# Where the spreads of B for states 1 and 3, and the step-size product, stand in TensorE's order of issue

## The chip, the cores and the metric

The kernel runs on one core of a Trainium2 chip. The core has TensorE (PE) for matrix products, with its weight loads shown apart (PEld), VectorE (DVE), ScalarE (ACT), GpSimd (POOL), SyncE (SP), which issues transfers here, and 16 DMA engines. The metric is the device time of one execution in microseconds (us); lower is better. L1168 and the like are lines of the kernel.

## The reference

The whole is a "macaron" block on x of 8 x 256 rows of 128: half a mixture-of-experts feed-forward, a Mamba block, and half the same feed-forward again. The change lies in the Mamba block:

```python
xz = x @ W_in.T
x_in, z = xz[..., :d], xz[..., d:]
gate = silu(conv(x_in) + b_conv) * z
delta = softplus(gate @ W_dt.T + b_dt)
BC = gate @ W_xproj.T
B_p, C_p = BC[..., :n], BC[..., n:]               # n = 16 states
delta_A = exp(delta * A)                          # one per state
delta_B_x = delta * B_p * gate                    # one per state
h = a * h + bx                                    # a scan over 256 steps
y = einsum('lbdn,bln->bld', hs, C_p) + x_res      # sum over the 16 states
```

Behind it stand a layer norm and the product with W_out. The batch and the steps are put side by side: 2048 rows of 128 channels.

## The kernel before

The 2048 rows are cut into 4 groups (q = 0 to 3) of 512 columns: two sequences of 256 steps. Channels lie on the partitions. In each group the 16 states (n = 0 to 15) go by one after another, each as a tile of 128 x 512, and each engine has its own instruction list, written out by hand and run in order; semaphores join the lists.

For one state, these steps follow each other:

1. ScalarE makes the decay exp(delta x A) (`decay`, L842), three states ahead of its loop step (`ACT_LAG`). Even states go to a PSUM bank, odd ones to SBUF.
2. The input of the scan is B x delta x gate. For the plain states (0, 1, 2, 3, 4, 6, 8, 10, 12, 14) TensorE spreads B's row over the partitions by a product with a selecting matrix (`spread_b`, L1168), and VectorE multiplies the spread row by the input (`b_times_input`, L1622). For the turned states (5, 7, 9, 11, 13, 15) ScalarE scales a transposed input (`scale_u`, L852) and TensorE transposes it back (`turn_scaled`, L1175).
3. VectorE scans (`scan`, L1639).
4. GpSimd multiplies by C's row (`step`, L617); the rows of C come by DMA, eight ahead.
5. TensorE adds the result up over the states, with an identity matrix, in a PSUM bank (`sum_states`, L1195).

The spreads of even states go to one PSUM bank (0), which is free once VectorE has read the one before. Odd inputs, turned or plain, go to two banks (2 and 3) by turns, and VectorE writes the product of plain states 1 and 3 back into the same bank; such a bank is free once the scan of two odd states before is through. So the spread of state 1 of the next group waits for scan 13, that of state 3 for scan 15. Counters of plain states keep the spreads in the order 0, 1, 2, 3, 4.

TensorE's list in a group is: sum n, then `prepare(q, n)`, then `feed(q, n)`. `feed` works at odd n: it fills the odd bank for state n + 4 and spreads the even state n + 5. From n = 11 on these reach into the next group. `prepare` makes the next group ready by way of the other summing bank: at n = 2 the product with W_xproj (L1118), at n = 5 the step-size product with W_dt (L1122) and four transposes of B (L1142), at n = 12 four transposes of U = delta x gate (`turn_u`, L1149). ScalarE turns the step-size product into delta by an absolute value (L800, step 8), a relu (L803), an exp and a log, GpSimd adds two parts (L594, step 11) and multiplies the next group's gate by delta (L598, step 12). The transposes of U and VectorE's first product of the next group wait for that. GpSimd's and VectorE's lists run groups 1 and 2 in a hardware loop; TensorE's and ScalarE's are written out.

Of the kernel before, what the change touches and what calls it, by code (L numbers as in the profile page):

```python
# [54 lines left out]
N = 16  # L55
# [10 lines left out]
PE_BC_AT, ACT_HI_AT, DVE_LO_AT, PE_DT_AT = 2, 5, 7, 5  # L66
# [19 lines left out]
B_LAG, TURN_LAG, ACT_LAG = 5, 4, 3  # L86
# [32 lines left out]
def plain_before(q, n):  # L119

    return q * len(PLAIN) + sum(m < n for m in PLAIN)
# [7 lines left out]
def side(n):  # L129

    return n // 2 % 2
# [7 lines left out]
def past(value):  # L139

    return not isinstance(value, int) or value > 0
# [35 lines left out]
def macaron_block(nc, x_in, experts_in, consts_in, vectors_in, mats_in, out):  # L177
    with ExitStack() as ctx:
# [214 lines left out]
        def next_bank(q):  # L393

            if isinstance(q, int):
                return ps[:, 7 - (q + 1) % 2, :]
            return ps[:, bass.ds(q * -1 + 8, 1), :].rearrange("p o t -> p (o t)")
# [556 lines left out]
        def _(pe):  # L954
# [142 lines left out]
            def mamba():  # L1097
# [19 lines left out]
                def through_w_bc(q, bank):  # L1117
                    pe.matmul(bank[0:BCR], mats[:, M_BC:M_BC + BCR], gate[:, group_cols(q)],  # L1118
                              start=True, stop=True).then_inc(bc_made, 1)

                def through_w_dt(q, bank):
                    pe.matmul(bank, mats[:, M_DT:M_DT + D], gate[:, group_cols(q)],  # L1122
                              start=True, stop=True).then_inc(dt_made, 1)
# [16 lines left out]
                def turned_b(q, bank):  # L1140
                    for c in range(GC):
                        m = pe.matmul(bank[:, c * N:(c + 1) * N], bc[0:BC_ROWS, q * GT + c * P:q * GT + (c + 1) * P],  # L1142
                                      sel_r[0:BC_ROWS, 0:N], start=True, stop=True)
                    m.then_inc(bt_made, 1)

                def turn_u(q):
                    pe.wait_ge(dg_ready, q + 1)
                    for c in range(GC):
                        t = pe.transpose(ps[:, PREP_BANK, c * P:(c + 1) * P], gate[:, q * GT + c * P:q * GT + (c + 1) * P], ident)  # L1149
                    t.then_inc(u_turned, 1)  # L1150
# [9 lines left out]
                def spread_b(q, n, bank=B_BANK):  # L1160
                    if n % 2 == 0:
                        read = plain_before(q, n) - (n - 1 in PLAIN)
                        if past(read):
                            pe.wait_ge(bx_ready, read)
                    else:
                        if past(q * N + n - 3):
                            pe.wait_ge(h_ready, q * N + n - 3)
                    pe.matmul(ps[:, bank, :], sel_r[0:BC_ROWS, n:n + 1].to_broadcast([BC_ROWS, P]),  # L1168
                              bc[0:BC_ROWS, bass.ds(q * GT, GT)], start=True, stop=True).then_inc(b_spread, 1)

                def turn_scaled(q, n):
                    pe.wait_ge(scaled_ready, turned_before(q, n) + 1)
                    pe.wait_ge(h_ready, q * N + n - 3)
                    for c in range(GC):
                        t = pe.transpose(ps[:, S_BANK + side(n), c * P:(c + 1) * P], scaled[:, side(n), c, :], ident)  # L1175
                    t.then_inc(scaled_turned, 1)

                def fill_odd(q, n):
                    if n in TURNED:
                        turn_scaled(q, n)  # L1180
                    else:
                        spread_b(q, n, S_BANK + side(n))

                def feed(q, n):
                    if n % 2:
                        fill_odd(q + (n + TURN_LAG) // N, (n + TURN_LAG) % N)
                        spread_b(q + (n + B_LAG) // N, (n + B_LAG) % N)

                def sum_states(q, n, first):
                    k = q * N + n  # L1190
                    pe.wait_ge(hc_ready, k + 1)
                    if n == 0 and not first:

                        pe.wait_ge(h_ready, (q - 1) * N + Y_AFTER + 2)
                    pe.matmul(y_bank(q), ident, hc[:, n % 4, :], start=(n == 0), stop=(n == N - 1)  # L1195
                              ).then_inc(hc_summed, 1)

                def prepare(q, n):
                    if n == PE_BC_AT:
                        if isinstance(q, int) and q == 0:  # L1200
                            pe.wait_ge(dt_read, 1)
                        else:
                            pe.wait_ge(yT_ready, q)
                        pe.wait_ge(gate_ready, GROUPS)
                        through_w_bc(q + 1, next_bank(q))
                    if n == PE_DT_AT:
                        pe.wait_ge(bc_ready, q + 2)
                        pe.wait_ge(c_copied, q + 2)
                        pe.wait_ge(gate_ready, GROUPS)
                        through_w_dt(q + 1, next_bank(q))  # L1210
                        pe.wait_ge(u_copied, q + 1)
                        turned_b(q + 1, ps[:, PREP_BANK, :])
                    if n == PE_U_AT:
                        pe.wait_ge(bt_copied, q + 2)
                        turn_u(q + 1)
# [16 lines left out]
                pe.wait_ge(gate_ready, GROUPS)  # L1232
                for n in range(N):
                    sum_states(0, n, True)
                    prepare(0, n)
                    feed(0, n)
                for q in range(1, GROUPS - 1):
                    for n in range(N):
                        sum_states(q, n, False)
                        prepare(q, n)  # L1240
                        feed(q, n)

                def y_rows(q):

# [73 lines left out]
            onehot(0)  # L1318
            ffn(0)
            mamba()  # L1320
            prefix(1)
            keep_clock(10)
# [457 lines left out]
```

## Time and profile before

| | us |
|---|---|
| median of 3 runs | 431.57 |
| lowest, highest | 430.73, 434.93 |
| the profiled execution | 432.42 |
| its span | 430.6 |
| TensorE busy | 391.0 |
| VectorE busy | 294.9 |
| GpSimd busy | 276.5 |
| ScalarE busy | 237.2 |

The span reaches from the first to the last instruction of the profiled execution; its own time holds 1.8 us more around it. The four groups of the Mamba stretch lie between about 165 and 281 us of the span; feed-forward stages stand before and after. TensorE's busy time is made up of overlapping matmuls, whose ends are modelled. A granted clock of 1.00 is 2.4 GHz, 0.50 is 1.2 GHz.

### The profile page before, as it was taken

What the parts mean: (1) busy time and instruction counts of PE and PEld (TensorE: products, weight loads), DVE (VectorE), ACT (ScalarE), POOL (GpSimd) and SP (SyncE); (2) the same over time, 40 slices, a digit from 0 to 9 for tenths busy, and PEclk for the clock granted to TensorE, in tenths of its full rate; (3) what the DMA queues carried; (4) which work ended last, traced back from release to release, by engine and by line L of the source; (5) the groups of instructions that cost most, each with busy time, mean ns of one, the idle gap of its engine ahead of it and who ended that gap; (6) DMA issues with size and microseconds to landing.
All of it is one profiled execution on the core that took longest, in us unless ns stands there. A gap on an engine that the chain in (4) does not pass through costs nothing.

```text
span 430.6 us, 10184 instructions
## 1 busy us (share of the span) xinstructions
PE 391.0 (91%) x2668; PEld 306.7 (71%) x2669; DVE 294.9 (68%) x774; ACT 237.2 (55%) x626; POOL 276.5 (64%) x271
## 2 busy tenths in 40 slices
PE   8679999999999799999989989993799999999990
PEld 6349999999999344443533435672499999999990
DVE  4765655555556968979879979889655555555564
ACT  3635444444444459975958958139454444444430
POOL 2147777777734213896888879767477767777341
PEclk9869999999999999998999999998899999999996
DMA  7953111111233006644454545001221111112125
GB/s 255 382 194 91 51 47 43 51 49 45 45 119 93 19 0 191 202 146 145 149 146 144 162 141 153 2 2 49 68 57 46 51 43 46 46 44 43 43 101 195
DMA packets 21598, 41.97 MB, mean 97 GB/s; under 512 B 4605, under 2 KB 6148, under 8 KB 21312
## 3 DMA queue, kind: packets, MB, share of 16 engines
q1 hardware_dynamic: 16576, 32.29, 23.4%
q0 software_dynamic: 4992, 9.32, 7.9%
q8 instruction: 13, 0.21, 0.2%
q14 instruction: 17, 0.14, 0.1%
HBM read 34.12 MB, written 8.39 MB: 99 GB/s over the span
## 4 chain that ended last, share of the span: by engine, by line
PE 66%; DVE 10%; issue 8%; POOL 7%; DMA 4%; ACT 3%; POOLq 0%; DVEq 0%; SPq 0%; ACTq 0%
PE ps L1034 32%; PE ps L1059 15%; PE ps L1195 6%; POOL shared L617 5%; PE ps L1029 2%; PE ps L1104 2%; DMA xg<-xn_rows,get_i 1%; PE ps L1168 1%; DVE ring_space L1639 1%; DMA gate<-expert_rows 1%; PE ps L1175 1%; PE ps L958 1%; POOL xn L594 1%; PE ps L984 1%; DVE x L1556 1%
## 5 line engine op out<-in xcount | busy, mean ns | idle before, releaser
L1034 PE MATMUL ps<-xT,w_now 128*128 128x128 f32 x1248 | 152.6, 275 | 0.9 <-ACT xT L717 0.7
L1034 PEld LDWEIGHTS ps<-xT,w_now 128*128 128x128 f32 x1248 | 145.8, 192 | 1.7 <-ACT xT L717 1.1
L1515 DVE TENSOR_TENSOR hidden<-ps,hidden 128x256 f32<-128x256 f32 x156 | 59.0, 420 | 84.8 <-PE ps L1034 84.7
L565 POOL DMA_INDIRECT expert_rows<-ysb,put_i x78 | 80.3, 1030 | 48.2 <-DVE ysb L1523 25.7
L734 ACT ACTIVATE hidden<-ps 128x256 f32<-128x256 f32 x156 | 51.3, 381 | 105.7 <-PE ps L1034 105.6
L557 POOL DMA_INDIRECT xg<-xn_rows,get_i x78 | 80.6, 1033 | 41.9 <-issue 15.2
L1059 PE MATMUL ps<-w_down,hidden 128*128 x624 | 82.0, 275 | 0.0
L617 POOL TENSOR_TENSOR shared<-ring_space,w_now 128x512 f32<-128x512 f32 x48 | 60.5, 1270 | 29.4 <-DVE ring_space L1639 15.1
L1059 PEld LDWEIGHTS ps<-w_down,hidden 128*128 128x128 f32 x624 | 75.7, 192 | 0.0
L1195 PE MATMUL ps<-shared,consts 128*128 128x512 f32 x128 | 67.6, 633 | 6.1 <-POOL shared L617 6.0
L727 ACT COPY w_now<-w_gate_up 128x512 f32 x78 | 48.1, 620 | 6.4 <-issue 6.4
L1195 PEld LDWEIGHTS ps<-shared,consts 128*128 128x128 f32 x128 | 20.7, 190 | 28.1 <-POOL shared L617 18.8
L1639 DVE TENSOR_TENSOR_SCAN ring_space<-ps,ring_space 128x512 f32<-128x512 f32 x32 | 38.4, 1200 | 0.0
L1639 DVE TENSOR_TENSOR_SCAN ring_space<-sb_decay,ps 128x512 f32<-128x512 f32 x31 | 37.4, 1207 | 0.3 <-PE ps L1175 0.3
L1507 DVE COPY w_now<-w_gate_up 128x512 f32 x78 | 35.0, 450 | 3.4 <-issue 3.1
L852 ACT ACTIVATE scaled<-ut,bt 128x128 f32<-128x128 f32 x96 | 30.4, 387 | 0.1
L842 ACT ACTIVATE ps<-xn,neg_a 128x510 f32<-128x510 f32 x32 | 21.9, 685 | 14.8 <-DVE ring_space L1639 13.4
L1523 DVE COPY ysb<-ps 128x128 f32<-128x128 f32 x70 | 20.4, 292 | 12.5 <-PE ps L1059 6.1
L1622 DVE TENSOR_TENSOR ring_space<-ps,gate 128x512 f32<-128x512 f32 x33 | 22.3, 677 | 5.4 <-PE ps L1168 4.6
L958 PE MATMUL ps<-ones_b 128*128 128x512 bf16 x76 | 22.9, 461 | 2.5 <-POOL xnT L506 1.4
L1029 PE MATMUL ps<-consts,xg 128*128 128x128 f32 x78 | 21.4, 274 | 3.1 <-DMA xg<-xn_rows,get_i 3.1
L842 ACT ACTIVATE sb_decay<-xn,neg_a 128x510 f32<-128x510 f32 x32 | 22.7, 710 | 2.2 <-DVE ring_space L1639 2.2
(197 smaller groups left out, 423.3 us busy)
## 6 DMA issues: line engine op xcount, KB each, us to landing
w_now<-c_rows SPq DMA_DIRECT2D x48, 256.0 KB, 3.3
w_gate_up<-in_experts SPq DMA_DIRECT2D x8, 512.0 KB, 8.9
shared<-c_rows SPq DMA_DIRECT2D x16, 256.0 KB, 3.6
xn_rows<-xn SPq DMA_DIRECT2D x8, 256.0 KB, 4.3
w_down<-in_experts SPq DMA_DIRECT2D x1, 2048.0 KB, 11.9
ring_space<-expert_rows SPq DMA_DIRECT2D x2, 1024.0 KB, 5.0
xg<-xn_rows,get_i POOLq DMA_INDIRECT x78, 2.7
expert_rows<-ysb,put_i POOLq DMA_INDIRECT x78, 2.3
```

The lines of the kernel that those rows point to most:

```text
L557: pool.indirect_dma_start(out=xg[:, r, :], out_offset=None, in_=xn_dram[l], in_offset=bass.IndirectOffsetOnAxis(ap=get_i[:, t:t + 1].bitca ...
L565: pool.indirect_dma_start(out=y_dram[l], in_=ysb[:, t % RING, :], in_offset=None, out_offset=bass.IndirectOffsetOnAxis(ap=put_i[:, t:t + 1 ...
L617: pool.tensor_tensor(hc[:, n % 4, :], hs[:, n % 4, :], c_row[n % C_RING], ALU.mult).then_inc(hc_ready, 1)
L727: nc.scalar.copy(w_now[:, slot % W_SLOTS, 0:F], flat_gate_up[:, bass.ds(at, F)]).then_inc(w_gate_ready, 1)
L734: nc.scalar.activation(gelu[:, slot % 2, half], ps[:, GATE_BANK[slot % 2], half], ACT.Gelu).then_inc(gelu_done, 1)
L842: nc.scalar.activation(to.rearrange("p (b t) -> p b t", b=2)[:, :, 1:L], from_delta, ACT.Exp, scale=neg_a[:, n:n + 1]).then_inc(sb_decay_r ...
L1034: m = pe.matmul(ps[:, bank, f * P:(f + 1) * P], w_now[:, slot % W_SLOTS, first + f * P:first + (f + 1) * P], xT[:, slot % X_SLOTS, :], sta ...
L1059: m = pe.matmul(ps[:, RESULT_BANK[slot % 2], 0:D], hact[:, slot % H_SLOTS, f * P:(f + 1) * P], flat_down[:, bass.ds(expert + f * D, D)], s ...
L1195: pe.matmul(y_bank(q), ident, hc[:, n % 4, :], start=(n == 0), stop=(n == N - 1)).then_inc(hc_summed, 1)
L1507: dve.tensor_copy(w_now[:, slot % W_SLOTS, F:GU], flat_gate_up[:, bass.ds(at + F, F)]).then_inc(w_up_ready, 1)
L1515: dve.tensor_tensor(hact[:, slot % H_SLOTS, half], ps[:, UP_BANK[slot % 2], half], gelu[:, slot % 2, half], ALU.mult).then_inc(hact_done, 1)
L1639: dve.tensor_tensor_scan(hs[:, n % 4, :], kept, added, 0.0, ALU.mult, ALU.add).then_inc(h_ready, 1)
```

## The change

Two things in TensorE's order of issue, and nothing else. Its waits stay as they are, each in front of its own instruction.

First, `feed` no longer fills the odd bank of the next group by the fixed distance of four. The spread of state 1 of the next group moves from n = 13 to n = 11, behind the spread of state 0; the spread of state 3 moves from n = 15 to n = 13, behind the spread of state 2. So state 1 stands ahead of sum 12 and state 3 ahead of sum 14. Second, at n = 5 `feed` (fill of state 9, spread of state 10) goes ahead of `prepare` (step-size product, transposes of B). The last group has no next one and stays as it was.

```diff
                 def feed(q, n):
-                    if n % 2:
-                        fill_odd(q + (n + TURN_LAG) // N, (n + TURN_LAG) % N)
-                        spread_b(q + (n + B_LAG) // N, (n + B_LAG) % N)
+                    if n % 2 == 0:
+                        return
+                    if n + TURN_LAG < N:
+                        fill_odd(q, n + TURN_LAG)
+                    spread_b(q + (n + B_LAG) // N, (n + B_LAG) % N)
+                    if N - 5 <= n < N - 1:
+
+                        fill_odd(q + 1, n + TURN_LAG + 2 - N)
...
                 for n in range(N):
                     sum_states(0, n, True)
-                    prepare(0, n)
-                    feed(0, n)
+                    if n == PE_DT_AT:
+                        feed(0, n)
+                        prepare(0, n)
+                    else:
+                        prepare(0, n)
+                        feed(0, n)
```

The loop over groups 1 and 2 is changed in the same way. `PE_DT_AT` is 5.

## Rows read from the trace of the kernel before

**Rows 1.** Waits of the Mamba stretch: who for whom, us in all, times, longest.
```profile
DVE ps L1622 <- PE ps L1168: 6.6, 4, 2.3
...
DVE ring_space L1622 <- PE ps L1168: 4.6, 7, 0.8
```

**Rows 2.** Timeline, VectorE: start, length, engine, line, operands; idle before, releaser.
```profile
193.46 0.70 DVE L1622 TENSOR_TENSOR ps<-ps,gate 128x512 f32<-128x512 f32 x1 [2.26 <-PE ps L1168]
...
195.29 0.66 DVE L1622 TENSOR_TENSOR ring_space<-ps,gate 128x512 f32<-128x512 f32 x1
...
222.89 0.70 DVE L1622 TENSOR_TENSOR ps<-ps,gate 128x512 f32<-128x512 f32 x1 [1.99 <-PE ps L1168]
...
224.63 0.67 DVE L1622 TENSOR_TENSOR ring_space<-ps,gate 128x512 f32<-128x512 f32 x1
...
244.66 1.21 DVE L1639 TENSOR_TENSOR_SCAN ring_space<-sb_decay,ps 128x512 f32<-128x512 f32 x1
...
250.96 0.70 DVE L1622 TENSOR_TENSOR ps<-ps,gate 128x512 f32<-128x512 f32 x1 [1.87 <-PE ps L1168]
...
252.69 0.67 DVE L1622 TENSOR_TENSOR ring_space<-ps,gate 128x512 f32<-128x512 f32 x1
```

**Rows 3.** Timeline of TensorE at the third change of group.
```profile
246.11 0.49 PE L1168 MATMUL ps<-bc,sel_r 64*128 64x512 f32 x1
...
246.91 1.13 PE L1195 MATMUL ps<-shared,consts 128*128 128x512 f32 x2 [0.31 <-POOL shared L617]
...
248.23 0.63 PE L1149 MATMUL ps<-consts,gate 128*128 128x128 f32 x4 [0.19 <-POOL gate L598]
...
249.36 1.12 PE L1195 MATMUL ps<-shared,consts 128*128 128x512 f32 x2 [0.51 <-POOL shared L617]
...
250.42 0.73 PE L1168 MATMUL ps<-bc,sel_r 64*128 64x512 f32 x2
```

**Rows 4.** Timeline of GpSimd at the same change.
```profile
246.82 1.26 POOL L598 TENSOR_TENSOR gate<-gate,xn  x1
...
248.05 1.26 POOL L617 TENSOR_TENSOR shared<-ring_space,w_now 128x512 f32<-128x512 f32 x1
...
249.27 2.49 POOL L617 TENSOR_TENSOR shared<-ring_space,shared 128x512 f32<-128x512 f32 x2
...
252.85 1.28 POOL L617 TENSOR_TENSOR shared<-ring_space,w_now 128x512 f32<-128x512 f32 x1 [1.09 <-DVE ring_space L1639]
```

**Rows 5.** Stretches: length, busy (instructions) per engine, TensorE clock, DMA share, GB/s.
```profile
core 0: us, PE busy (x) PEld busy (x) DVE busy (x) ACT busy (x) POOL busy (x), PEclk, DMA share, GB/s
...
199.00:200.00 1.00, 1.00 (x2) 0.23 (x1) 1.00 (x3) 1.00 (x3) 1.00 (x1) 0.50 0.40 150
...
224.80:253.00 28.20, 26.18 (x80) 11.31 (x79) 25.41 (x29) 21.81 (x49) 23.80 (x20) 1.00 0.54 151
...
240.00:244.00 4.00, 4.00 (x16) 2.14 (x15) 4.00 (x5) 4.00 (x12) 3.39 (x3) 1.00 0.62 159
```

**Rows 6.** Timeline of TensorE around step 5 of the second whole group.
```profile
235.63 1.10 PE L1122 MATMUL ps<-gate,mats 128*128 128x512 f32 x2
...
237.19 0.65 PE L1175 MATMUL ps<-consts,scaled 128*128 128x128 f32 x4
...
237.78 0.50 PE L1168 MATMUL ps<-bc,sel_r 64*128 64x512 f32 x1
...
240.56 0.50 PE L1168 MATMUL ps<-bc,sel_r 64*128 64x512 f32 x1
```

**Rows 7.** Chain that ended last: GpSimd's queue at its loop's end.
```profile
248.20 0.04 POOLq L623
```

**Rows 8.** Timelines of ScalarE (first) and VectorE (others) around step 5.
```profile
237.72 0.69 ACT L800 ACTIVATE hidden<-ps,vectors 128x512 f32<-128x512 f32 x1
...
238.40 0.69 DVE L1622 TENSOR_TENSOR ring_space<-ps,gate 128x512 f32<-128x512 f32 x1 [0.62 <-PE ps L1168]
...
241.25 0.67 DVE L1622 TENSOR_TENSOR ring_space<-ps,gate 128x512 f32<-128x512 f32 x1
```

**Rows 9.** Timeline of TensorE, sum 1 of the first whole group.
```profile
198.56 1.87 PE L1195 MATMUL ps<-shared,consts 128*128 128x512 f32 x2 [0.46 <-POOL shared L617]
```

More of the change, by code:

```diff
@@ L1239, in mamba @@
                         sum_states(q, n, False)
-                        prepare(q, n)
-                        feed(q, n)
+                        if n == PE_DT_AT:
+                            feed(q, n)
+                            prepare(q, n)
+                        else:
+                            prepare(q, n)
+                            feed(q, n)
                 def y_rows(q):
```

## The prediction

> **What bounds the kernel now.** I first asked the list of waits of the Mamba stretch who stands still for whom [rows 1]. VectorE's largest wait there is its product of B and input (L1622) waiting for the spread of B on TensorE (L1168): 6.6 us in four waits where the product is written back into PSUM, and 4.6 us in seven where it goes to SBUF. Only plain states 1 and 3 are written back into PSUM, so the first sum is nearly all one place: state 1 of a new group. The timeline of VectorE then shows it three times, once per change of group [rows 2]: the product of state 1 starts after idle times of 2.26, 1.99 and 1.87 us, together 6.12 us.
>
> The timelines of TensorE and GpSimd around the third change say why [rows 3, 4]. TensorE runs in order: spread of state 0 (246.11), sum 12 (246.91), the transposes of U (248.23), sum 13 (249.36) and only then the spreads of states 1 and 2 (250.42). Sum 12 needs GpSimd's product 12, the transposes need GpSimd's gate product (246.82 to 248.08), sum 13 needs its product 13 (248.05 to 249.32). The spread of state 1 needs none of these. Its own condition, scan 13 of the old group, was met at 245.87 [rows 2], 4.5 us before it ran. VectorE waits for GpSimd by way of TensorE's order of issue.
>
> Inside a group the bound is another one. The table of stretches shows TensorE without idle time in the middle of a group (4.00 of 4.00 us), and over a whole group it is busy 26.18 of 28.20 us, VectorE 25.41, GpSimd 23.80, ScalarE 21.81 [rows 5]. The stretch before and the feed-forward stretch behind are not touched; what ends Mamba earlier starts all behind it earlier.
>
> **Part 1, the spreads of states 1 and 3.** Nothing is added or removed: three spreads of state 1 and three of state 3 change place. State 1 goes from behind sum 13 to behind the spread of state 0; state 3 from behind sum 15 to behind the spread of state 2, ahead of sum 14.
>
> State 1: TensorE gets there when the spread of state 0 is through, at about 246.11 + 0.43 = 246.54, where 0.43 is what the first of the two spreads at 250.42 leaves between its start and the next matmul (0.73 for two that overlap, 0.50 for one alone: [rows 3, 6]; I take the mean of bounds 0.36 and 0.50). Scan 13 ended 0.67 us before, so it doesn't wait. It ends near 247.0, and sum 12 starts there instead of at 246.91. The 0.1 us is hidden: the transposes behind sum 12 wait for the gate product until 248.23, and sum 13 stays tied to GpSimd's product 13. Without that cover it would cost 3 x 0.43 = 1.3 us.
>
> VectorE then runs the product of state 1 and scan 0 inside its idle time. What it meets next is the product of state 2, which needs the spread of state 2. That one now stands directly behind sum 13, at 250.42, where state 1 stood; so the product of state 2 starts where that of state 1 started. The gain is the distance between the two starts [rows 2]: 195.29 - 193.46 = 1.83, 224.63 - 222.89 = 1.74 and 252.69 - 250.96 = 1.73, together 5.30 us. These distances are the product (0.6) and scan 0 (1.13) themselves, and both fit in the idle times of 1.87 to 2.26.
>
> State 3: it now runs at about 250.85, where state 2 ran, so sum 14 doesn't move; its own condition, scan 15, stands ahead of the product of state 0 in VectorE's order, and that product ended 1.87 us before 250.96 [rows 2]. The spread of state 4 behind sum 15 comes 0.43 us earlier.
>
> Does the rest follow? GpSimd's product 0 of the new group started at 252.85, waiting for scan 0 [rows 4]. It can now start at 251.76, when products 14 and 15 are through: 1.09 earlier, not 1.73. Product 1 follows at 253.0; by product 2 or 3 GpSimd, at 1.27 us a state, has caught up with scans that start 1.73 earlier. TensorE makes up likewise: sum 0 gains about 1 us, sum 3, from which TensorE is full, the whole 1.7. What is late next is VectorE's product of state 2 behind product 13, sum 13 and one spread, with some 0.2 to 0.5 us of idle time left.
>
> A small debit: the first instruction of VectorE's loop body is the product of state 1, so the jump back, hidden now, comes into the open once. GpSimd's loop instruction is a row of 0.04 us [rows 7]; between 0 and 0.1, I take 0.1. Part 1: 5.30 - 0.1 = 5.2 us.
>
> **Part 2, the feeding of step 5 ahead of the step-size product.** Now TensorE does product (235.63), B transposes, fill of state 9 (237.19), spread of state 10 (237.78) [rows 6]. Turned round, spread and fill come 237.19 - 235.63 = 1.56 us earlier and the product (237.78 - 237.19) + 0.50 = 1.09 later at most. VectorE's idle 0.62 before the product of state 10 [rows 8] goes; with the like in the other two groups some 3 x 0.62 = 1.9 us. But the next spread, of state 12, stays at 240.56 [rows 6], since TensorE is full and its total in this stretch is the same. At 0.62 from spread to product (237.78 to 238.40), VectorE can start state 12 at 241.18, where it now starts at 241.25 [rows 8]: 0.07 of the 0.62 is kept, the rest becomes a wait at state 12.
> The cost side: ScalarE's reading of the product starts at 237.72, directly behind its own decay [rows 8]; the product ended at 235.63 + 1.10 = 236.73 and will end about 237.82. That is a wait of at most 0.1 us. ScalarE works in order, so its next decay would wait too, but it leads VectorE there by three states. The bounds are -1.9 us (all idle time kept as gain) and +3.3 us (1.09 three times, on the path); the row nearest is 241.18 against 241.25, so I take 0.
>
> **The clock.** In the first whole group TensorE's granted clock stood at 0.50, the lower of its two levels, 1.2 GHz [rows 5]; the neighbouring stretches show it from about 198.8 to 202.2. The sum of state 1 that was under way took 1.87 us [rows 9], where sum 13 of a later group took 1.12 [rows 3]. From one product of state 1 to the next that group lasted 222.89 - 193.46 = 29.43 us, the group behind it 250.96 - 222.89 = 28.07 [rows 2]; they do the same work, so the fall cost 1.36. Just ahead of it TensorE had idled 0.46 us before sum 1 [rows 9] and about as long before sum 0. The new order fills most of this, since these sums no longer wait for a late scan 0 and 1. So I count the 1.36 as a likely gain, but not a sure one: in the group behind, like idle times stood at the same sums and the clock didn't fall.
> The Trainium skill (TensorE: Matmul & The Clock Gate, Part 1) says that the throttled clock is the default and that activity releases it. By that rule a fuller TensorE doesn't fall here, and the 1.36 us goes; the second group, with the same gaps and no fall, shows that it isn't these gaps alone.
>
> **The sum.** The profiled execution took 432.42 us with a span of 430.6; it lies 0.85 above the median of 431.57. 432.42 - 5.2 - 1.36 = 425.86, so **425.9**. Against the median alone the two ends would be 431.57 - 6.56 = 425.0, if every run had the fall, and 431.57 - 5.2 = 426.4, if those near the median had none; 425.9 lies between them. I take 1% as what a measurement can tell from no change, that is 427.25 us.
>
> **Rivals.**
> *The clock falls all the same* at a change of group: 432.42 - 5.2 = 427.2. For it: idle times of 0.2 and 0.5 us ahead of the U transposes and sum 13 stay.
> *TensorE is full and gives little back.* For it: 26.18 busy of 28.20 [rows 5] leaves 2.0 us per group, hardly more than the 1.73 I want back. If only the idle time ahead of sums 0 and 1 can be had, about 2 x 0.46 per group, the gain is 2.8: 429.6. Against it: the idle times ahead of sums 12 and 13 and in the transposes' place add up to the rest. The Trainium skill (Perfetto Trace Analysis, Identifying Performance Opportunities) says that a kernel generally gets faster through its most-contended engine. No work of TensorE goes away here, so by that rule no more than its idle 2.0 us per group is to be had; the row gives the 2.0.
> *Part 2 keeps its idle time as well:* 425.9 - 1.9 = 424.0. Against it speaks the spread of state 12.
> *Slower: the line behind the spread of state 1.* TensorE stops at it if scan 13 isn't through, and sum 12, the U transposes, sum 13 and the spread of state 2 stop behind it. Its place is 246.54, its cover 0.67 us. Sum 13 has another 0.6 before it moves (idle 0.19 and 0.51 less the 0.1 used above: [rows 3]). From there each us is lost at each of three changes; at 0.67 + 0.6 + 1.73 = 3.0 us of lateness the gain is used up, and one more us makes 432.4 + 3 = 435.4. It needs VectorE to fall far behind TensorE just there, and nothing shows that.
>
> **How the numbers follow.** Chances: forecast 0.50, the clock falls 0.20, TensorE full 0.15, part 2 gains 0.10, slower 0.05. The range reaches from 424.0 to 429.6, which also takes in most of the bounds of part 2. Faster than 427.25: nearly all of the first, half of the second, all of the fourth, 0.66; slower by over 1%: 0.05; the rest, 0.29, lies between.
>
> **What would show it.** Right: the spread of state 1 ahead of sum 12 and no wait for it; VectorE's idle time before the product of state 1 gone, one of 0.2 to 0.5 before state 2; scan 0 of the new group ending before GpSimd's product 15; changes of group 1.7 apart from the old ones, the same to the end. For part 2: no idle time before state 10, a new one before state 12, and ScalarE's reading without a wait. Wrong it would be if TensorE stood idle before the spread of state 1, or if the idle time came back as waits for the spreads of states 6 to 14, or if a stretch at the lower clock stood in one of the new groups.

## The result, and the profile after the change

The changed kernel took 427.13 us (median of 4 executions) against 432.88 of the kernel before (median of 4): ratio 0.9869, 95% interval 0.9827 to 0.9910. One execution of the changed kernel took 1354 us; it is in that median and not in the ratio, and the median of the other three (426.06 to 427.35) is 426.91. The forecast was 425.9 in a range of 424.0 to 429.6; the time lies nearer to the rival in which the clock falls all the same, 427.2. The profiled execution of the changed kernel took 427.35 us with a span of 425.5; before it was 432.42 and 430.6.

VectorE's timeline after the change, for the three changes of group (columns as in [rows 2]; L1635 was L1622, the scan L1652 was L1639):

```profile
194.20 0.69 DVE L1635 TENSOR_TENSOR ring_space<-ps,gate 128x512 f32<-128x512 f32 x1 [0.41 <-PE ps L1168]
194.81 1.21 DVE L1652 TENSOR_TENSOR_SCAN ring_space<-sb_decay,ps 128x512 f32<-128x512 f32 x1
...
217.94 0.69 DVE L1635 TENSOR_TENSOR ring_space<-ps,gate 128x512 f32<-128x512 f32 x1 [0.32 <-POOL gate L598]
218.60 0.70 DVE L1635 TENSOR_TENSOR ps<-ps,gate 128x512 f32<-128x512 f32 x1
...
220.58 0.69 DVE L1635 TENSOR_TENSOR ring_space<-ps,gate 128x512 f32<-128x512 f32 x1 [0.16 <-PE ps L1168]
221.19 1.21 DVE L1652 TENSOR_TENSOR_SCAN ring_space<-sb_decay,ps 128x512 f32<-128x512 f32 x1
...
244.31 0.69 DVE L1635 TENSOR_TENSOR ring_space<-ps,gate 128x512 f32<-128x512 f32 x1 [0.32 <-POOL gate L598]
244.92 0.69 DVE L1635 TENSOR_TENSOR ps<-ps,gate 128x512 f32<-128x512 f32 x1
245.51 1.21 DVE L1652 TENSOR_TENSOR_SCAN ring_space<-ps,ring_space 128x512 f32<-128x512 f32 x1
246.87 0.69 DVE L1635 TENSOR_TENSOR ring_space<-ps,gate 128x512 f32<-128x512 f32 x1
247.48 1.21 DVE L1652 TENSOR_TENSOR_SCAN ring_space<-sb_decay,ps 128x512 f32<-128x512 f32 x1
```

The product of state 1 (the row written back into `ps`, 244.92) follows that of state 0 without idle time, where it had waited 1.87 to 2.26 us. What is left is a short wait ahead of state 2: 0.41 us at the first change, 0.16 at the second, and 0.15 at the third, where no releaser is marked (245.51 + 1.21 to 246.87).

TensorE at the third change, and GpSimd beside it (columns as in [rows 3, 4]; the sum L1200 was L1195):

```profile
242.05 0.73 PE L1168 MATMUL ps<-bc,sel_r 64*128 64x512 f32 x2
242.82 1.12 PE L1200 MATMUL ps<-shared,consts 128*128 128x512 f32 x2
244.14 0.63 PE L1149 MATMUL ps<-consts,gate 128*128 128x128 f32 x4 [0.19 <-POOL gate L598]
245.28 1.13 PE L1200 MATMUL ps<-shared,consts 128*128 128x512 f32 x2 [0.51 <-POOL shared L617]
246.33 0.73 PE L1168 MATMUL ps<-bc,sel_r 64*128 64x512 f32 x2
```

```profile
243.96 1.26 POOL L617 TENSOR_TENSOR shared<-ring_space,w_now 128x512 f32<-128x512 f32 x1
245.19 2.50 POOL L617 TENSOR_TENSOR shared<-ring_space,shared 128x512 f32<-128x512 f32 x2
247.65 2.49 POOL L617 TENSOR_TENSOR shared<-ring_space,w_now 128x512 f32<-128x512 f32 x2
```

The two spreads, states 0 and 1, stand together (242.05, x2) ahead of sum 12, and the idle times behind them, 0.19 and 0.51, are the same as before. GpSimd goes from product 15 of the old group to product 0 of the new one (247.65) without the 1.09 us of [rows 4].

To see where the time goes I take the start of scan 1 in each of the four groups (a VectorE row of the scan) and the distances between them. Two fixed points more: the product with W_out and the first expert product of the second feed-forward, both on TensorE.

| | before | after | gained so far |
|---|---|---|---|
| first scan 1 | 164.71 | 165.48 | -0.77 |
| second | 195.87 | 194.81 | 1.06 |
| third | 225.21 | 221.19 | 4.02 |
| fourth | 253.28 | 247.48 | 5.80 |
| product with W_out starts | 284.60 | 278.80 | 5.80 |
| its length | 3.82 | 5.44 | |
| first expert product | 309.93 | 305.16 | 4.77 |
| span | 430.6 | 425.5 | 5.1 |

The distances shrink by 1.83, 2.96 and 1.78 us. The middle one holds the clock fall of [rows 5, 9], which the trace after doesn't have in any group. All traces here have stretches at the lower level in the first 36 us, somewhere between 288 and 306 behind Mamba, and near the end. What I call a fall from here on is one beside these. The trace after has it under the product with W_out:

```profile
core 0: us, PE busy (x) PEld busy (x) DVE busy (x) ACT busy (x) POOL busy (x), PEclk, DMA share, GB/s
194.20:220.58 26.38, 25.58 (x79) 11.32 (x78) 25.35 (x28) 21.52 (x49) 23.63 (x20) 1.00 0.50 160
220.58:246.87 26.29, 25.51 (x79) 11.33 (x78) 25.29 (x29) 21.75 (x49) 23.56 (x20) 1.00 0.50 161
...
278.00:280.00 2.00, 2.00 (x17) 2.00 (x17) 1.72 (x11) 0.00 (x0) 1.60 (x2) 0.87 0.00 0
280.00:282.00 2.00, 2.00 (x12) 2.00 (x11) 1.56 (x6) 1.14 (x4) 0.62 (x2) 0.50 0.04 12
282.00:284.00 2.00, 2.00 (x16) 2.00 (x16) 1.80 (x7) 1.69 (x7) 1.56 (x2) 0.77 0.00 0
```

The first two lines are whole groups between two products of state 2, at full clock. TensorE is busy 25.51 of 26.29 us. The like stretch before, from product of state 2 to product of state 2 in the second whole group (the one of [rows 5] is 0.14 us longer), was:

```profile
224.63:252.69 28.06, 26.04 (x79) 11.31 (x78) 25.27 (x29) 21.67 (x48) 23.65 (x19) 1.00 0.54 151
```

So TensorE's idle time in a group fell from 2.02 to 0.78 us. The last three lines of the table after show the lower level (0.50, 1.2 GHz) at 280 to 282, with TensorE busy all the time, as it had been in every stretch of 2 us from 266 on. The 32 matmuls with W_out took 5.44 instead of 3.82 us there (start and length; after, then before):

```profile
278.80 5.44 PE L1265 MATMUL ps<-out_w,gate 128*128 128x128 f32 x32
...
284.60 3.82 PE L1252 MATMUL ps<-out_w,gate 128*128 128x128 f32 x32
```

Step 5 of the second whole group, TensorE, ScalarE and VectorE (as in [rows 6, 8]):

```profile
231.61 0.60 PE L1175 MATMUL ps<-consts,scaled 128*128 128x128 f32 x4
232.14 0.49 PE L1168 MATMUL ps<-bc,sel_r 64*128 64x512 f32 x1
232.56 1.12 PE L1122 MATMUL ps<-gate,mats 128*128 128x512 f32 x2
...
236.50 0.50 PE L1168 MATMUL ps<-bc,sel_r 64*128 64x512 f32 x1
```

```profile
232.97 0.70 ACT L842 ACTIVATE sb_decay<-xn,neg_a 128x510 f32<-128x510 f32 x1
233.72 0.69 ACT L800 ACTIVATE hidden<-ps,vectors 128x512 f32<-128x512 f32 x1
```

```profile
233.69 0.65 DVE L1635 TENSOR_TENSOR ring_space<-ps,gate 128x512 f32<-128x512 f32 x1
...
237.13 0.69 DVE L1635 TENSOR_TENSOR ring_space<-ps,gate 128x512 f32<-128x512 f32 x1 [0.54 <-PE ps L1168]
```

The fill and the spread of state 10 stand ahead of the step-size product (232.56). VectorE's product of state 10 (233.69) has no idle time left; that of state 12 (237.13), which had none [rows 8], now waits 0.54 us for the spread at 236.50. ScalarE reads the step-size product 0.05 us after its own decay (232.97 + 0.70 = 233.67, start 233.72).

### The profile page after: what moved, and what is told of

Its sections match the earlier page's. It is cut to its first block, busy times and chain, and to the rows that moved or that the text cites. A ratio compares the mean times of both kernels' runs of the same rounds, so it can differ in the third digit from the quotient of the medians.

```text
span 425.5 us, 10184 instructions
## 1 busy us (share of the span) xinstructions
PE 389.3 (91%) x2668; PEld 307.1 (72%) x2669; DVE 294.4 (69%) x774; ACT 237.5 (56%) x626; POOL 277.0 (65%) x271
## 4 chain that ended last, share of the span: by engine, by line
PE 76%; ACT 6%; DVE 5%; POOL 5%; issue 4%; DMA 3%; SPq 0%; POOLq 0%; DVEq 0%; ACTq 0%
PE ps L1034 32%; PE ps L1059 16%; PE ps L1200 13%; PE ps L1168 3%; POOL shared L617 3%; PE ps L1029 2%; PE ps L1175 2%; PE ps L1104 2%; DMA xg<-xn_rows,get_i 1%; PE ps L958 1%; DVE x L1569 1%; ACT xn L667 1%; DMA ring_space<-expert_rows 1%; POOL x L545 1%; PE ps L984 1%
## 5 line engine op out<-in xcount | busy, mean ns | idle before, releaser
L1200 PE MATMUL ps<-shared,consts 128*128 128x512 f32 x128 | 66.3, 626 | 2.6 <-POOL shared L617 2.4
L1652 DVE TENSOR_TENSOR_SCAN ring_space<-ps,ring_space 128x512 f32<-128x512 f32 x32 | 38.3, 1198 | 0.0
L1200 PEld LDWEIGHTS ps<-shared,consts 128*128 128x128 f32 x128 | 20.5, 189 | 23.7 <-POOL shared L617 15.1
L1652 DVE TENSOR_TENSOR_SCAN ring_space<-sb_decay,ps 128x512 f32<-128x512 f32 x31 | 37.4, 1205 | 0.3 <-PE ps L1175 0.3
L1635 DVE TENSOR_TENSOR ring_space<-ps,gate 128x512 f32<-128x512 f32 x33 | 22.2, 676 | 5.0 <-PE ps L1168 4.0
```

Of the source, the lines that this page charges most:

```text
L1652: dve.tensor_tensor_scan(hs[:, n % 4, :], kept, added, 0.0, ALU.mult, ALU.add).then_inc(h_ready, 1)
```

## The experiments

One scale serves all runs: the distances between the starts of scan 1, from each trace. They belong to the groups alone, while the whole time also takes in what differs in the stretches ahead of and behind them. Where an expectation gives 24.2 or 22.3 for a first distance, it is counted from scan 3 of the first group; from scan 1 that is 31.2 or 29.3. The last column is scan 1 to scan 15 of the last group.

| kernel | first scan 1 | distances | last group | clock fall in a group |
|---|---|---|---|---|
| before | 164.71 | 31.16, 29.34, 28.07 | 22.89 | at 199 |
| before, second trace | 166.92 | 31.16, 28.21, 28.08 | 22.91 | none |
| after | 165.48 | 29.33, 26.38, 26.29 | 22.89 | none |
| after, second trace | 165.78 | 29.34, 26.36, 26.30 | 22.91 | none |
| after, third trace | 167.85 | 29.33, 26.38, 26.27 | 22.91 | none |
| part 1 alone | 164.68 | 29.32, 26.44, 26.35 | 22.90 | none |
| part 2 alone | 165.70 | 31.17, 28.10, 27.97 | 22.90 | none |
| state 1 alone | 165.64 | 29.35, 27.03, 26.94 | 23.65 | none |
| spread of state 1 at step 9 | 165.58 | 30.61, 28.96, 27.63 | 22.90 | at 219 |
| half sums | 165.45 | 28.90, 25.74, 25.63 | 22.91 | none |
| state 2 early | 166.46 | 28.80, 26.21, 26.05 | 22.50 | none |
| state 2 early, second trace | 165.41 | 28.81, 26.22, 26.03 | 22.49 | none |
| after, more filler ahead of Mamba | 164.70 | 29.32, 26.37, 26.27 | 22.90 | none |

Traces of the same code agree within 0.03 us in every distance without a fall; that is the scale's grain.

### Part 1 alone

The step-size product goes back ahead of the feeding of its step; the spreads of states 1 and 3 stay as changed (in both places where the order was turned).

```diff
-                    if n == PE_DT_AT:
+                    if False:
                         feed(0, n)
                         prepare(0, n)
```

> Only the spreads of states 1 and 3 are moved; at step 5 the step-size product stands ahead of the feeding, as before. My theory (the first part is the whole gain): from scan 1 of a group to scan 1 of the next 22.3, 26.3 and 26.3 us, as in the changed kernel (before: 24.2, 29.3 and 28.1), VectorE again idle some 0.6 us ahead of the product of state 10 and not ahead of state 12, and 426 to 428 us. Rival (the second part carries some of it): each distance 0.3 to 0.6 us longer than in the changed kernel, and 428 to 429 us.

Measured: 428.11 us (median of 4) against 432.55 before on the same chip, ratio 0.9875 (0.9806 to 0.9943). The distances are those of the changed kernel plus 0.06 us in the second and the third. VectorE's product of state 10 in the second and the third group (start, length, idle time):

```profile
207.19 0.69 DVE L1635 TENSOR_TENSOR ring_space<-ps,gate 128x512 f32<-128x512 f32 x1 [0.62 <-PE ps L1168]
...
233.62 0.69 DVE L1635 TENSOR_TENSOR ring_space<-ps,gate 128x512 f32<-128x512 f32 x1 [0.62 <-PE ps L1168]
```

The wait of 0.62 at state 10 is there again, and none at state 12. So part 1 carries the gain; part 2 adds 0.06 us a group. The expectation's 426 to 428 us was missed by 0.1, its distances were not.

### Part 2 alone

`feed` as in the kernel before; only the order at step 5 is turned.

```diff
-                    if n % 2 == 0:
-                        return
-                    if n + TURN_LAG < N:
-                        fill_odd(q, n + TURN_LAG)
...
+                    if n % 2:
+                        fill_odd(q + (n + TURN_LAG) // N, (n + TURN_LAG) % N)
+                        spread_b(q + (n + B_LAG) // N, (n + B_LAG) % N)
```

> Only the order at step 5 is turned round; the spreads of states 1 and 3 stand where they stood before. My theory (TensorE is full there, so the idle time only moves): VectorE idle ahead of state 12 in place of state 10, the distances from scan 1 to scan 1 within 0.1 us of those of before (24.2, 28.1 where the clock holds or 29.4 where it falls, and 28.1), and 430.5 to 433.5 us. Rival (the idle time is kept as gain): each distance some 0.6 us shorter, 1.9 us in all.

Measured: 432.16 us (median of 10) against 432.55 (13), ratio 0.9973 (0.9935 to 1.0012): no difference that this measurement can tell. VectorE in the second group, states 12 and, at the change, 1:

```profile
212.80 0.69 DVE L1630 TENSOR_TENSOR ring_space<-ps,gate 128x512 f32<-128x512 f32 x1 [0.54 <-PE ps L1168]
...
222.65 0.70 DVE L1630 TENSOR_TENSOR ps<-ps,gate 128x512 f32<-128x512 f32 x1 [1.99 <-PE ps L1168]
```

The wait has gone from state 10 to state 12, and the 1.99 us at state 1 stay. Against the second trace of the kernel before the distances are 0.11 shorter in the second and the third group (28.10 and 27.97 against 28.21 and 28.08).

### State 1 alone

Part 2 and the move of state 1 stay; the spread of state 3 goes back behind sum 15.

```diff
+                    if n == N - 1:
+                        fill_odd(q + 1, 3)
                     spread_b(q + (n + B_LAG) // N, (n + B_LAG) % N)
-                    if N - 5 <= n < N - 1:
-
-                        fill_odd(q + 1, n + TURN_LAG + 2 - N)
+                    if n == N - 5:
+                        fill_odd(q + 1, 1)
```

> The changed kernel, but the spread of state 3 stands behind sum 15 again; state 1 stays ahead of sum 12. My theory: state 1 carries the gain, and state 3 is needed for the last part of it: VectorE waits some 0.5 us for the spread of state 3 at each change of group, distances from scan 1 to scan 1 of 22.3, 26.8 and 26.8 us, and 427.5 to 429 us. Rival (state 3 has no part): 22.3, 26.3 and 26.3 us and no wait at state 3. Second rival (state 1 alone gives nothing, the wait moves to state 3): a wait of 1.7 us at state 3 and the distances of before.

Measured: 429.18 us (one run). At the second change VectorE waits ahead of state 2 as in the changed kernel, and now ahead of state 3 too:

```profile
221.41 0.69 DVE L1636 TENSOR_TENSOR ring_space<-ps,gate 128x512 f32<-128x512 f32 x1 [0.17 <-PE ps L1168]
...
223.78 0.70 DVE L1636 TENSOR_TENSOR ps<-ps,gate 128x512 f32<-128x512 f32 x1 [0.55 <-PE ps L1168]
```

State 3 lies behind scan 1, so its wait at a change shows in the distance that begins there. The loss against the changed kernel is 0.65 us in the second and the third distance and 0.76 in the last group (23.65 against 22.89). So of the gain of some 1.8 at a change, 0.65 to 0.76 is kept only because state 3 moves too.

### The changed kernel and the kernel before once more

Nothing is edited in these three: a second and a third trace of the changed kernel and a second one of the kernel before.

> The changed kernel once more, for the clock of TensorE. My theory: in the groups the clock holds, since the idle times ahead of sums 0 and 1 are filled: no stretch at the lower level between 165 and 275 us. The product with W_out behind Mamba, 5.4 us at the lower level in the changed kernel's first trace and 3.8 before: if the fall there belongs to the thin products ahead of it, it returns (5.4 us again); if it is chance of the moment, it is as likely gone (3.8 us, and the run 0.7 to 1.6 us shorter).

> The kernel before once more, for TensorE's clock. If the fall to the lower level in the first whole group belongs to its idle times ahead of sums 0 and 1, it is there again and that group's distance from scan 1 to scan 1 is 29.3 us; if it is chance, 28.1 us, and a stretch of some 3.4 us at the lower level stands somewhere else, as it did with the second part alone (at 310 us) and with the first part alone (at 305 us).

> The changed kernel, timed in more rounds beside the kernel before and the next version on one chip. From the distances of the traces so far (82.0 us for three changes of group against 87.4 of the kernel before in its second trace) I expect 5.4 us less than before, a ratio near 0.9875, and 426.5 to 427.5 us. For the clock: 5.4 us for the product with W_out if the fall there belongs to this kernel's order, 3.8 if it is chance.

Measured: the changed kernel 427.08 us (one run) and 427.71 (median of 6, on another chip) against 433.4 there (11), ratio 0.9864 (0.9826 to 0.9902), where 426.5 to 427.5 were expected; the kernel before 433.44 (one run). Stretches of the second trace of the kernel before, the place of the fall in the first trace and the place of one in this:

```profile
198.00:200.00 2.00, 1.39 (x4) 0.48 (x3) 2.00 (x4) 2.00 (x6) 1.68 (x2) 1.00 0.32 84
200.00:202.00 2.00, 1.54 (x6) 0.69 (x6) 2.00 (x3) 1.08 (x4) 1.56 (x2) 1.00 0.39 134
...
312.00:314.00 2.00, 2.00 (x11) 2.00 (x11) 0.00 (x0) 1.77 (x6) 1.63 (x2) 0.50 0.22 66
```

The same code, with idle times of 2.27, 1.99 and 1.87 us ahead of state 1 as in the first trace, ran at full clock through all its groups. The fall came at 312. In the third trace of the changed kernel it is neither in a group nor at W_out:

```profile
280.00:282.00 2.00, 2.00 (x19) 2.00 (x19) 1.86 (x13) 0.00 (x0) 1.48 (x2) 1.00 0.00 0
...
308.00:310.00 2.00, 2.00 (x11) 2.00 (x11) 0.47 (x2) 1.57 (x5) 1.39 (x3) 0.50 0.11 33
```

Its product with W_out took 3.82 us, in the second trace 5.45. So the place of the fall differs between executions of the same code. Of the thirteen traces of the table, two have a fall in a group, two at W_out and nine somewhere from 302 to 316 (one of these beside the one in its group); one has none in these places. It seems to keep its price there: from the first expert product to the end it is 120.54 to 122.43 us in the nine and 119.11 to 120.67 in the other four. Between the two undisturbed sets of distances the change is worth 1.83, 1.83 and 1.79 us, together 5.45 (87.45 against 82.00).

### The spread of state 1 another pair earlier

To test the slower rival, the spreads of states 0 and 1 go to step 9, and with them everything that stands behind them in TensorE's list.

```diff
-                    spread_b(q + (n + B_LAG) // N, (n + B_LAG) % N)
-                    if N - 5 <= n < N - 1:
-
-                        fill_odd(q + 1, n + TURN_LAG + 2 - N)
+                    if n != N - 5:
+                        spread_b(q + (n + B_LAG) // N, (n + B_LAG) % N)
+                    if n == N - 7:
+                        spread_b(q + 1, 0)
+                        fill_odd(q + 1, 1)
+                    if n == N - 3:
+                        fill_odd(q + 1, 3)
```

> The changed kernel, with the spreads of states 0 and 1 of the next group pulled further ahead, behind the feeding of step 9, so that TensorE reaches them before their conditions are met. It tests the rival that the change could lose by the line behind a waiting spread. That rival's mechanism: TensorE stands some 2 us at the spread of state 1 until scan 13 is through, sums 10 and 11 and the fill of state 15 stop behind it, scan 15 comes 1.9 us later and the next group 1.3 us: distances from scan 1 to scan 1 of 30.6, 27.7 and 27.6 us (changed kernel 29.3, 26.4, 26.3) and about 431 us. If such a line costs nothing since TensorE's later work makes up for it: the distances of the changed kernel and 427 us.

Measured: 432.11 us (one run) against 432.95 before on that chip. TensorE at the third change, and the scan of VectorE behind it:

```profile
244.66 0.49 PE L1168 MATMUL ps<-bc,sel_r 64*128 64x512 f32 x1 [0.92 <-DVE ring_space L1638]
245.79 0.49 PE L1168 MATMUL ps<-bc,sel_r 64*128 64x512 f32 x1 [0.64 <-DVE ring_space L1655]
246.21 1.98 PE L1203 MATMUL ps<-shared,consts 128*128 128x512 f32 x4
248.03 0.60 PE L1175 MATMUL ps<-consts,scaled 128*128 128x128 f32 x4
```

```profile
248.75 1.22 DVE L1655 TENSOR_TENSOR_SCAN ring_space<-sb_decay,ps 128x512 f32<-128x512 f32 x1 [1.91 <-PE ps L1175]
```

TensorE stands 0.92 us for the read of the even bank ahead of the spread of state 0 and 0.64 for the scan ahead of that of state 1. Behind both stand two sums and a fill of the old group (248.03), and VectorE's scan of that fill waits 1.91. The price is 1.28 and 1.34 us a change without a fall (30.61 against 29.33, 27.63 against 26.29); the second distance has a fall of its own and is left out (28.96). The line of the slower rival exists, then, and the change stays clear of it. How much of the price belongs to the spread of state 0 and how much to that of state 1, this run doesn't part.

### Half of the sums

To see whether TensorE is the bound inside a group now, the sums of states 4 to 11 in the first three groups run over half of the columns.

```diff
+                    width = GT // 2 if 4 <= n < 12 and not (isinstance(q, int) and q == GROUPS - 1) else GT
-                    pe.matmul(y_bank(q), ident, hc[:, n % 4, :], ...
+                    pe.matmul(y_bank(q)[:, 0:width], ident, hc[:, n % 4, 0:width], ...
```

> The changed kernel, but in the first three groups the sums of states 4 to 11 add only the first half of the columns, so TensorE has 8 x 0.45 = 3.6 us less work in a group; the second half of these sums is left out. My theory (after the change TensorE is the bound inside a group): distances from scan 1 to scan 1 fall from 26.3 to 25.4 to 25.8 us, where VectorE's own 25.5 us of work is next, its waits ahead of state 12 vanish, and the run gets 2 to 2.5 us shorter. Rival (scans, GpSimd's product and its steps for delta are the bound already): 26.1 to 26.4 us.

Measured: 425.01 us (one run). Two whole groups, between products of state 2:

```profile
193.74:219.48 25.74, 23.44 (x79) 10.91 (x78) 25.24 (x29) 21.48 (x49) 23.64 (x20) 1.00 0.50 165
219.48:245.10 25.62, 23.34 (x79) 10.92 (x78) 25.18 (x28) 21.66 (x49) 23.53 (x20) 1.00 0.55 164
```

TensorE's busy time falls by 2.1 us a group (3.6 were expected) and the distance by 0.64 to 0.66, and the wait at state 12 is gone. TensorE was the bound inside a group, but VectorE, busy 25.24 of 25.74, stands right behind it.

### The spread of state 2 ahead of sum 13

The wait of 0.16 to 0.41 us ahead of state 2 suggests a next step: its spread goes directly behind the U transposes. A routing step that stands in the last group begins at state 3 instead of 4.

```diff
-ROWS_FROM, ROWS_STEPS = 4, 8
+ROWS_FROM, ROWS_STEPS = 3, 8
...
                     if n % 2 == 0:
+                        if n == PE_U_AT:
+                            spread_b(q + 1, 2)
                         return
...
-                    spread_b(q + (n + B_LAG) // N, (n + B_LAG) % N)
+                    if n != N - 3:
+                        spread_b(q + (n + B_LAG) // N, (n + B_LAG) % N)
```

> The changed kernel with two moves into idle times that its trace still shows on TensorE: the spread of state 2 of the next group goes ahead of sum 13 (behind the transposes of U), and in the last group the thin products with the old rows begin at step 3 in place of step 4, where TensorE waits 0.87 us. If TensorE is full else: distances from scan 1 to scan 1 0.15 to 0.4 us shorter (29.0, 26.2, 26.1) and the last group from scan 1 to scan 15 22.4 in place of 22.9 us, 0.8 to 1.3 us in all. If the idle times only move on: 29.3, 26.4, 26.3 and 22.9.

> The version with the spread of state 2 ahead of sum 13 and the thin products from step 3 on, beside the changed kernel on one chip. By its distances (28.8, 26.2, 26.05 and 22.5 us against 29.3, 26.4, 26.3 and 22.9) it should be 1.35 us shorter than the changed kernel, some 425.5 us; if the times don't show that, the gain of the groups is taken back behind them.

Measured: 425.5 us (median of 4) against 432.95, ratio 0.9824 (0.9741 to 0.9907); and 424.22 (median of 6) against 433.4 before and 427.71 of the changed kernel on the same chip, ratio to before 0.9793 (0.9750 to 0.9836). TensorE at the third change, in the second of these runs:

```profile
243.38 0.63 PE L1149 MATMUL ps<-consts,gate 128*128 128x128 f32 x4 [0.19 <-POOL gate L598]
244.29 0.50 PE L1168 MATMUL ps<-bc,sel_r 64*128 64x512 f32 x1 [0.29 <-DVE ring_space L1638]
244.72 1.12 PE L1203 MATMUL ps<-shared,consts 128*128 128x512 f32 x2
```

The spread (244.29) waits 0.29 us for the read of the even bank, in time in which TensorE stood idle ahead of sum 13 anyway. It is the fastest version, but not by the 3.5 us between the medians. In the profiled pair the distances give 0.92 (81.06 against 81.98) and the last group 0.42, together 1.34. Another 2.44 is the start of the first scan 1 (165.41 against 167.85), ahead of all that the edit touches: the granted clock of the changed kernel's trace is low at 10 to 17 us of the span as well, that of the other only from 22 us on. I count 1.3 us for the edit; that the rest of the difference of medians is such starts is likely, but not shown.

### More filler ahead of Mamba

To shift the groups against the place of the fall, the filler matmuls ahead of Mamba's first transposes go from 4 to 12.

```diff
-                keep_clock(4)
+                keep_clock(12)
```

> The changed kernel with eight idle bf16 matmuls more on TensorE ahead of Mamba's first transposes, which moves all of Mamba by about 1.4 us and changes nothing in it. If the fall of the clock during the product with W_out belongs to the work around it, the product takes 5.4 us again; if it hangs on the moment at which that work comes, it takes 3.8 us, and a stretch at the lower level stands elsewhere. The run itself 428 to 429 us.

Measured: 424.33 us (one run), distances as in the changed kernel. The shift didn't come: the first scan 1 starts at 164.70. The trace of part 1 alone, at the lower clock in the same places of the first 30 us, has it at 164.68, so the filler found room in idle time. As a test of the clock it is inconclusive. But it is a run of the same groups with no fall between 30 and 290 us and W_out in 3.82 us, and none from 302 to 316 either.

## Why the prediction was right, and where it wasn't

**The bound.** Right: VectorE waited for GpSimd by way of TensorE's order. With the spread of state 1 ahead of sum 12 its idle time is gone, though sum 13 still waits 0.51 us for GpSimd.

**State 1.** Forecast 1.83, 1.74 and 1.73; measured 1.83, 1.83 and 1.79. TensorE doesn't stand before the spread of state 1 (242.05, x2, no wait), and nothing behind it came later. The debit for VectorE's jump back was put at 0.1; from the product of state 0 to that of state 1 it is 0.66 us at the second change, where the jump lies, and 0.61 at the third, so 0.05 shows. The idle time left ahead of state 2 was put at 0.2 to 0.5; it is 0.15 to 0.41. Against the forecast sum of 5.2 stand 5.45, of which part 2 is 0.06 to 0.11 in two groups.

**State 3.** The prediction followed its place and gave it no sum of its own. Its move carries 0.65 to 0.76 us of the gain at each change: what state 1 frees is late again one odd state on, if state 3 stays behind.

**Part 2.** Right: forecast 0, with 0.07 kept and the wait moved to state 12; measured 0.06 to 0.11 a group and 0.53 to 0.55 us at state 12. ScalarE waits 0.05, forecast at most 0.1.

**TensorE full.** As a limit on the gain this rival fell: the whole 5.4 came. Inside a group it holds: the half sums gave 0.64 a group. The Trainium skill (Perfetto Trace Analysis, Identifying Performance Opportunities) says that a kernel generally gets faster through its most-contended engine. The half sums agree with it; the change itself took no work off TensorE and still shortened a group from 28.06 to 26.29 us, 1.24 of it out of idle time (2.02 to 0.78) and 0.53 out of busy time (26.04 to 25.51), whose ends are modelled.

**The clock, the step that failed.** The prediction counted the 1.36 us of the fall as a likely gain, since the new order fills the idle time ahead of sums 0 and 1. That cause is not shown. For it: both falls inside a group came just behind waits of TensorE, 0.47 and 0.46 us ahead of sums 0 and 1 in the first trace, 0.92 and 0.64 ahead of the spreads at step 9; two of the four traces with such waits have a fall in a group, and none of the nine others, which have no wait ahead of sums 0 and 1. Against it: the kernel before with the same waits had no fall in its groups in a second trace, and neither had part 2 alone; both had one at 310 to 316. Nor did a fuller TensorE keep the clock up at W_out, where it had been busy 2.00 of 2.00 us from 266 on. The changed kernel had one under W_out in two traces (5.44 and 5.45 against 3.82), at 306 to 312 in the third; with more filler ahead of Mamba there was none. For this pair nothing of the term is left: 1.13 went from a group (29.34 against 28.21 of the same group in the second trace; the 1.36 was read against another group), and 1.62 came at W_out. Without it the sum is 432.42 - 5.2 = 427.2; measured 427.35 in the profiled execution. That the two are so close is partly luck: in this pair the groups gave 6.57 us with the fall in them (88.57 to 82.00), a later first scan 1 took 0.77 and W_out 1.62, and the stretches behind W_out gave 0.59 and 0.33 back. What decides the place of the fall, and whether the new order keeps it out of the groups, stays open.

**Slower.** The line forms where the spread stands two steps earlier still, and costs some 1.3 us a change there, with the spread of state 0 moved along; in this change scan 13 was through in time.

## What to carry to other kernels

Ask of a waiting instruction whether it waits for its own condition or in the line behind another's; the spread whose condition had been met for 4.5 us gave most of its wait back by standing earlier (87.45 - 82.11 = 5.34 of 6.12 us with part 1 alone), and the next one of its kind had to move along. Inside a group, where TensorE was full, turning two steps round hardly did more than move the wait. A loss that one trace shows once and the next group doesn't is not yet a gain to be had: take a second trace of the unchanged kernel before it goes into a sum.

## What the runs showed of the hardware

The same code starts Mamba at different times: the first scan 1 lies at 164.68 to 167.85 us over thirteen traces, although none of the edits but one (the filler) lies ahead of it. The traces differ by then in the stretches at the lower clock in the first 36 us. Three with them at 10 to 15 and 20 to 28, the first of the kernel before among them, start at 164.68 to 164.71; seven with one at 22 to 30 alone, as the first of the changed kernel, at 165.41 to 165.78. The Trainium skill (TensorE: Matmul & The Clock Gate, Part 1) calls the number of matmuls that run at the lower clock at a kernel's start run-variable; these starts agree. The granted clock also fell where TensorE was busy 2.00 of 2.00 us (0.87 at 278 to 280 after, 0.50 at 280 to 282). So two whole times of single runs of this kernel can differ by 3 us for no cause in the code, while the distances inside a trace repeat to 0.03.
